# Column bias of the first attention layer: from TensorE matmuls into bank to a VectorE add at eviction, with a new order table

### Which function is being tuned?

```python
# layer 0
q, k, v = x @ Wq, ctx @ Wk, ctx @ Wv              # Wq 128x1024, Wk and Wv 256x1024
logits = einsum('bhqd,bhkd->bhqk', q, k) * 64 ** -0.5
col_bias = zeros((64, 64))
col_bias = col_bias.at[:, token_indices_A].set((-20 * (1 - mask_A))[:, None])
col_bias = col_bias.at[:, token_indices_B].set((-20 * (1 - mask_B))[:, None])
probs = softmax(logits + col_bias)
x = x + (einsum('bhqk,bhkd->bhqd', probs, v) @ Wo + bo)
# layers 1, 2, 3
xn = x * rsqrt(mean(x * x) + 1e-5) * norm_w
q, k, v = xn @ wq, ctx @ wk, ctx @ wv             # k and v: 4 heads of 8, each for 4 query heads
x = x + softmax(q k^T / sqrt(8)) v @ wo
```

### What does the change do?

- The bias matmuls, their tiles `BV` and `BI` and the 24 row copies that filled these are gone. A tile `bias` of 128x64 is built once by 16 small VectorE operations, from indices and masks that are loaded onto all partitions.
- In layer 0, VectorE adds the bias while it takes a unit from its bank to E (the bank is free after this), takes the maximum from E in SBUF, and GpSimd subtracts the maximum in place. Layers 1 to 3 keep their steps.
- The loads at the start come in another order: cin of group 1 moves ahead of the weights, wv comes in two halves, cin of group 2 comes before wq.
- All slots of the table are new, and `PERIOD` goes from 45.24 to 44.96.

```diff
-PERIOD = 45.24
+PERIOD = 44.96
-    "k": {0: (84.41, 59.32, 70.44, 94.24)},
+    "k": {0: (93.46, 67.8, 74.75, 101.09)},
-    "s": {0: (132.33, 133.47), 1: (167.69,), 2: (200.45,), 3: (233.29,)},
+    "s": {0: (140.31, 144.76), 1: (176.38,), 2: (207.52,), 3: (241.24,)},
-    "t": {0: (149.37, 151.52, 152.38, 152.81),
+    "t": {0: (155.48, 159.57, 160.88, 160.44),
-    "st": {0: (276.7,)},
+    "st": {0: (275.86,)},
...
         def sync_program(e):
             e.dma_start(cin[0][:, :, :], c_r[0]).then_inc(l_c[0].sem, 16)
-            for half in (slice(0, 512), slice(512, 1024)):
-                e.dma_start(wk0[:, :, half], wk_r[:, :, half]).then_inc(l_wk[half.start // 512].sem, 16)
-            e.dma_start(wv0[:, :, :], wv_r).then_inc(l_wv.sem, 16)
+            e.dma_start(cin[1][:, :, :], c_r[1]).then_inc(l_c[1].sem, 16)
+            halves = (slice(0, 512), slice(512, 1024))
+            for i, half in enumerate(halves):
+                e.dma_start(wk0[:, :, half], wk_r[:, :, half]).then_inc(l_wk[i].sem, 16)
+            for i, half in enumerate(halves):
+                e.dma_start(wv0[:, :, half], wv_r[:, :, half]).then_inc(l_wv[i].sem, 16)
             e.dma_start(xin[0][:, :, :], x_r[0]).then_inc(l_x[0].sem, 16)
+            e.dma_start(cin[2][:, :, :], c_r[2]).then_inc(l_c[2].sem, 16)
             e.dma_start(wq0[:, :], t["L0_xattn_Wq"]).then_inc(l_wq.sem, 16)
-            for i in range(1, 3):
-                e.dma_start(cin[i][:, :, :], c_r[i]).then_inc(l_c[i].sem, 16)
...
         def gpsimd_program(e):
+                elif kind == "sub":
+                    E3 = heads(E[s][u][:, :])
+                    w.wait_ge(d_max, ("max", g, l, u))
+                    e.tensor_tensor(E3, E3, wide(stat[s][u][:, 0:8]), ALU.subtract).then_inc(g_sub.sem, 1)
...
         def tensor_program(e):
-                    w.wait_ge(l_bias, 23)
-                    for b2 in range(2):
-                        for h2 in range(2):
-                            lo = 64 * h2
-                            e.matmul(bank[h2][64 * b2:64 * b2 + 64, :], BV[lo:lo + 64, 64 * b2:64 * b2 + 64],
-                                     BI[lo:lo + 64, :], start=True, stop=False, skip_group_check=True)
...
-                                                 start=False, stop=True, skip_group_check=True)
+                                                 start=True, stop=True)
...
         def vector_program(e):
+                if kind == "add":
+                    w.wait_ge(p_s, ("s", g, l, u // 2))
+                    if g >= NS:
+                        w.wait_ge(p_ev, ("pv", g - NS, 3, 0))
+                    e.tensor_tensor(heads(E[s][u][:, :]), heads(bank_of["scores", g, l, u][:, :]),
+                                    bias[:, :].rearrange("p (a k) -> p a k", a=1).to_broadcast([128, 8, 64]), ALU.add
+                                    ).then_inc(d_add.sem, 1)
+                elif kind == "max" and l == 0:
+                    w.wait_ge(d_add, ("add", g, l, u))
+                    if g >= NS:
+                        w.wait_ge(g_nrm, ("nrm", g - NS, 3, u))
+                    e.tensor_reduce(stat[s][u][:, 0:8], heads(E[s][u][:, :]), AX, ALU.max).then_inc(d_max.sem, 1)
```

More of the change, by code:

```diff
@@ L10 @@
 F32 = mybir.dt.float32
-BF16 = mybir.dt.bfloat16
 I32 = mybir.dt.int32
@@ L28 @@
 SCALE8 = float(np.float32(1.0) / np.sqrt(8).astype(np.float32))
-PERIOD = 45.24
+PERIOD = 44.96
 PE_TIME = {
     "cT": {0: (0,)},
-    "k": {0: (84.41, 59.32, 70.44, 94.24)},
[L38 to L42, removed]
-    "s": {0: (132.33, 133.47), 1: (167.69,), 2: (200.45,), 3: (233.29,)},
-    "t": {0: (149.37, 151.52, 152.38, 152.81),
[L45 to L53, removed]
+    "k": {0: (93.46, 67.8, 74.75, 101.09)},
+    "v": {0: (83.02, 108.23, 97.41, 110.89)},
+    "k3": {0: (105.2,)},
+    "v3": {0: (126.93,)},
+    "xT": {0: (104.55,)},
+    "q0": {0: (133.74, 137.19, 136.33, 135.47)},
+    "s": {0: (140.31, 144.76), 1: (176.38,), 2: (207.52,), 3: (241.24,)},
+    "t": {0: (155.48, 159.57, 160.88, 160.44),
+          1: (192.86, 194.82, 194.17, 193.73),
+          2: (222.91, 224.65, 222.42, 228.11),
+          3: (261.48, 261.04, 256.58, 257.02)},
+    "pv0": {0: (161.41, 163.5)},
+    "wo0": {0: (167.5,)},
+    "xt": {1: (172.86,), 2: (202.66,), 3: (235.9,)},
+    "q": {1: (174.8,), 2: (205.04,), 3: (238.33,)},
+    "pv": {1: (197.23,), 2: (231.45,), 3: (265.28,)},
+    "wo": {1: (200.06,), 2: (234.27,), 3: (268.27,)},
@@ L54 @@
 }
 ACT_TIME = {
[L56 to L75, removed]
+    "cT": {0: (1.59,)},
+    "k": {0: (95.38, 69.71, 78.98, 103)},
+    "v": {0: (86.77, 110.43, 99.38, 113.3)},
+    "k3": {0: (107.25,)},
+    "v3": {0: (128.52,)},
+    "xT": {0: (106.43,)},
+    "q0": {0: (134.79, 138.25, 137.65, 137.15)},
+    "exp": {0: (145.71, 150.92, 153.63, 151.74),
+            1: (180.81, 187.85, 183.78, 185.93),
+            2: (213.22, 211.89, 215.05, 220.73),
+            3: (255.84, 244.68, 246.05, 251.1)},
@@ L76 @@
+    "et": {0: (157.2, 160.27, 162.37, 161.88),
+           1: (193.56, 195.46, 194.85, 194.36),
+           2: (223.59, 225.35, 223.1, 229.64),
+           3: (262.17, 261.67, 257.69, 259.52)},
+    "pv0": {0: (162.86, 164.9)},
+    "x2": {1: (172.7,), 2: (201.86,), 3: (235.4,)},
+    "xt": {1: (173.27,), 2: (203.08,), 3: (236.36,)},
+    "q": {1: (175.42,), 2: (205.79,), 3: (239.08,)},
+    "pv": {1: (198.38,), 2: (232.6,), 3: (266.5,)},
 }
 DVE_TIME = {
[L78 to L93, removed]
@@ L94 @@
-    "wo0": {0: (161.39,)},
-    "ssq": {1: (167.41,), 2: (200.91,), 3: (232.8,)},
-    "wo": {1: (192.86,), 2: (227.89,), 3: (263.85,)},
+    "add": {0: (141.49, 143.93, 149.28, 146.82)},
+    "max": {0: (143.05, 145.95, 150.16, 148.19),
+            1: (177.49, 178.17, 180.14, 180.82),
+            2: (209.51, 208.63, 213.12, 216.73),
+            3: (248.13, 242.36, 243.04, 247.26)},
+    "sum": {0: (147.51, 151.63, 156.52, 154.55),
+            1: (182.87, 190.3, 184.79, 187.41),
+            2: (214.68, 219.17, 217.61, 221.74),
+            3: (257.47, 255.9, 249.5, 252.11)},
@@ L97 @@
+    "rcp": {0: (149.96, 153.66, 157.88, 156.32),
+            1: (184.24, 191.65, 187.21, 188.76),
+            2: (217.41, 220.26, 218.97, 223.87),
+            3: (258.82, 257.27, 250.87, 254.34)},
+    "wo0": {0: (171.28,)},
+    "ssq": {1: (174.82,), 2: (206.04,), 3: (238.92,)},
+    "sub": {1: (179.04, 182.18, 181.5, 183.55),
+            2: (211.55, 210.19, 213.99, 218.28),
+            3: (250.18, 243.92, 245.28, 248.81)},
+    "wo": {1: (200.94,), 2: (234.92,), 3: (269.69,)},
 }
 POOL_TIME = {
-    "xb": {0: (127.21,)},
@@ L100 @@
[L100 to L104, removed]
+    "xb": {0: (109.95,)},
+    "sub": {0: (143.81, 147.94, 152.08, 148.99)},
+    "nrm": {0: (151.04, 153.93, 158.15, 156.6),
+            1: (184.51, 191.93, 187.48, 189.88),
+            2: (217.68, 221.33, 219.25, 224.15),
+            3: (259.1, 257.54, 251.14, 254.61)},
@@ L105 @@
+    "ms": {1: (175.31,), 2: (210.63,), 3: (240.09,)},
 }
 SP_TIME = {
-    "cT": {0: (95.24,)},
-    "kr": {1: (130.98,), 2: (112.98,), 3: (167.22,)},
-    "xT": {0: (185.22,)},
-    "st": {0: (276.7,)},
+    "cT": {0: (51.27,)},
+    "kr": {1: (118.77,), 2: (174.8,), 3: (152.3,)},
+    "xT": {0: (208.33,)},
+    "st": {0: (275.86,)},
 }
@@ L176, in xattn_kernel @@
         wos = sb("wos", [128, 3, 128])
-        BV = sb("BV", [128, 128], BF16)
-        BI = sb("BI", [128, 512], BF16)
+        bias = sb("bias", [128, 64])
+        idx = sb("idx", [128, 4], I32)
+        iota = sb("iota", [128, 64])
+        mk = sb("mk", [128, 2])
+        idf = sb("idf", [128, 2, 4])
+        eq = sb("eq", [128, 4, 64])
         powers = sb("powers", [128, 2, NP])
@@ L216, in xattn_kernel @@
             for i, unit in zip(at, units):
-                held[i] = ("sub", g, l, unit)
+                held[i] = ("add" if l == 0 else "sub", g, l, unit)
                 bank_of["scores", g, l, unit] = banks[i]
@@ L229, in xattn_kernel @@
         l_ident = signal("l_ident", ["ident"], 16)
-        l_wq, l_wv = (signal(n, [n], 16) for n in ("l_wq", "l_wv"))
-        l_wk = [signal(f"l_wk{i}", [i], 16) for i in range(2)]
+        l_wq = signal("l_wq", ["l_wq"], 16)
+        l_wk, l_wv = ([signal(f"{n}{i}", [i], 16) for i in range(2)] for n in ("l_wk", "l_wv"))
         l_sm = signal("l_sm", range(17), 16)
-        l_b = signal("l_b", range(5), 16)
-        l_bias = signal("l_bias", range(24), 16)
+        l_b = signal("l_b", range(7), 16)
         l_x = [signal(f"l_x{s}", range(s, NG, NS), 16) for s in range(NS)]
@@ L239, in xattn_kernel @@
                 for l in range(3)]
-        g_zero = signal("g_zero", ["BV", "BI", "KB", *range(NVB)])
+        g_zero = signal("g_zero", ["KB", *range(NVB)])
         g_xb = signal("g_xb", of(POOL_ORDER, "xb"))
@@ L243, in xattn_kernel @@
         g_inv = signal("g_inv", of(POOL_ORDER, "ms"))
+        g_sub = signal("g_sub", of(POOL_ORDER, "sub"))
         g_nrm = signal("g_nrm", of(POOL_ORDER, "nrm"))
```

(80 more changed lines are left out.)

### What does the profiler show before the change?

One profiled execution on the slowest core, in us unless ns is written; L12 is line 12 of the kernel. 1 busy time (PEld: TensorE's weight loads), 2 busy tenths in 40 slices (PEclk: granted clock), 3 DMA queues, 4 the chain that ended last, 5 costly groups with the idle time before them and its releaser, 6 DMA issues.

```text
span 1539.8 us, 56680 instructions
## 1 busy us (share of the span) xinstructions
PE 1468.3 (95%) x24128; PEld 1177.8 (76%) x24128; DVE 1076.4 (70%) x2303; ACT 1105.1 (72%) x2529; POOL 644.1 (42%) x755
## 2 busy tenths in 40 slices
PE   6999999999999999999999999999999999999875
PEld 4777777877777777778777778777778877877754
DVE  2367777766777676776777776777776777777874
ACT  2567777777776777777777777777777777777764
POOL 3134444444444444444444444444444444444542
PEclk9999999999999999999999999999999999999985
DMA  4000000000000000000000000000010000000000
GB/s 140 20 22 22 24 25 23 15 24 24 24 25 16 20 23 24 24 26 12 24 24 24 25 26 13 23 24 25 24 26 13 23 25 25 18 18 16 12 13 8
DMA packets 56933, 36.92 MB, mean 24 GB/s; under 512 B 16874, under 2 KB 55786, under 8 KB 56682
## 3 DMA queue, kind: packets, MB, share of 16 engines
q1 hardware_dynamic: 56528, 33.24, 7.9%
q10 hardware_dynamic: 154, 0.07, 0.0%
HBM read 16.45 MB, written 4.19 MB: 13 GB/s over the span
## 4 chain that ended last, share of the span: by engine, by line
PE 93%; DVE 3%; issue 2%; ACT 1%; DMA 1%; POOL 0%; SPq 0%
PE bank L415 15%; PE bank L480 15%; PE bank L407 14%; PE bank L498 7%; PE bank L442 7%; PE bank L471 7%; PE bank L517 7%; PE bank L489 4%; PE bank L460 4%; PE bank L377 3%; PE bank L523 3%; PE bank L504 3%; PE bank L430 2%; PE bank L423 2%; PE bank L451 1%
## 5 line engine op out<-in xcount | busy, mean ns | idle before, releaser
L361 POOL TENSOR_TENSOR E<-E,st 128x512 f32<-128x512 f32 x512 | 529.4, 1042 | 671.7 <-DVE st L684 671.6
L671 DVE TENSOR_REDUCE st<-bank 128x8 f32<-128x512 f32 x512 | 334.8, 680 | 199.7 <-PE bank L471 132.4
L681 DVE TENSOR_REDUCE st<-E 128x8 f32<-128x512 f32 x512 | 334.4, 664 | 96.7 <-ACT E L593 95.7
L593 ACT ACTIVATE E<-E,inv 128x256 f32<-128x256 f32 x768 | 344.3, 511 | 60.1 <-DVE E L677 58.9
L677 DVE TENSOR_TENSOR E<-bank,st 128x512 f32<-128x512 f32 x512 | 338.0, 676 | 0.1
L598 ACT COPY E<-bank 128x512 f32<-128x512 f32 x512 | 296.5, 594 | 57.7 <-PE bank L480 57.3
L480 PE MATMUL bank<-ident,E 128*128 128x128 f32 x2048 | 299.7, 278 | 13.4 <-POOL E L361 12.7
L480 PEld LDWEIGHTS bank<-ident,E 128*128 128x128 f32 x2048 | 247.2, 144 | 58.2 <-POOL E L361 15.6
L415 PE MATMUL bank<-wv,cT 128*128 128x512 f32 x512 | 243.9, 599 | 0.1
L407 PE MATMUL bank<-cT,wk 128*128 128x256 f32 x1024 | 243.8, 382 | 0.0
L407 PEld LDWEIGHTS bank<-cT,wk 128*128 128x128 f32 x1024 | 186.5, 192 | 22.6 <-issue 1.9
(11 more groups left out here) (64 smaller groups left out, 1590.0 us busy)
## 6 DMA issues: line engine op xcount, KB each, us to landing
KB<-K SPq DMA_DIRECT2D x1536, 8.0 KB
cin<-in_ctx SPq DMA_DIRECT2D x32, 256.0 KB, 3.3
xin<-in_x SPq DMA_DIRECT2D x32, 128.0 KB, 2.2
out<-xN SPq DMA_DIRECT2D x32, 128.0 KB, 2.9
wk<-in_L_xattn_Wk SPq DMA_DIRECT2D x2, 512.0 KB, 5.8
wv<-in_L_xattn_Wv SPq DMA_DIRECT2D x1, 1024.0 KB, 9.5
wq<-in_L_xattn_Wq SPq DMA_DIRECT2D x1, 512.0 KB, 10.0
wo<-in_L_xattn_Wo SPq DMA_DIRECT2D x1, 512.0 KB, 5.2
```

The costliest lines, as they stand in the source:

```text
L361: e.tensor_tensor(E3, E3, wide(stat[s][u][:, 16:24]), ALU.mult).then_inc(g_nrm.sem, 1)
L593: m = e.activation(E[s][u][:, 256 * p:256 * p + 256], E[s][u][:, 256 * p:256 * p + 256], ACT.Exp, scale=inv[s][:, p:p + 1])
L671: e.tensor_reduce(stat[s][u][:, 0:8], heads(bank_of["scores", g, l, u][:, :]), AX, ALU.max).then_inc(d_max.sem, 1)
L681: e.tensor_reduce(stat[s][u][:, 8:16], heads(E[s][u][:, :]), AX, ALU.add).then_inc(d_sum.sem, 1)
```

### How long did it take before?

| What | Before |
|---|---|
| time, median of 3 (lowest to highest) | 1533.19 us (1532.54 to 1535.61) |
| the profiled execution: its time, its span | 1541.79 us, 1539.8 us |
| PE busy | 1468.3 us (95%) |
| DVE / ACT / POOL busy | 1076.4 us (70%) / 1105.1 us (72%) / 644.1 us (42%) |
| PE share of the chain that ended last | 93% |
| PE busy in 0 to 20 us | 7.02 us |
| PE busy in 20 to 40 us | 20.00 us |
| PE busy in 200 to 1400 us | 1176.0 us (390.60 + 390.13 + 395.29) |
| PE busy in 1400 to 1540 us | 107.83 us, granted clock 0.84 |
| landing of one 512 KB half of wk | 5.8 us after issue |

### Did it help?

Faster: a run takes 1.6% less time than it did.

The changed kernel takes 1509.63 us (1508.93 to 1511.18, 4 runs), against 1534.4 us for the kernel before in the same session. The ratio is 0.9838, with a 95% interval of 0.9819 to 0.9857: 1.6% faster, about 25 us. The profiled executions differ by more, 1507.5 us of span against 1539.8 us, because the profiled execution of before was slow for its kernel (1541.79 us, where its runs have a median near 1534 us). The profiles say where the time lies, and the waits in the profile of before are somewhat larger than in its usual execution.

The account below looks back on a forecast made before the run. TensorE, busy 95% of the span, was taken to bound the kernel. 1533.2 us less 14 for the bias matmuls and 4 for the loads, with zero for the other engines and the end, gave 1515 us, range 1502 to 1530.

Parts of the forecast that it names:

- The bias matmuls: Four bias matmuls ahead of each layer 0 score step leave TensorE: about 0.225 us a step, 64 steps, 14 us gained.
- The loads: At the start, group 1's context moves second in the queue; first key matmul at 9 to 10 us, 4 us gained.
- Costs nothing while their slack lasts: Work moved between VectorE and GpSimd is free; layer 0 subtractions add 133 us to GpSimd, 42% to about 51% busy.
- The step that failed: Steady part: TensorE idle only 24 us from 200 to 1400 us; new table covers the longer softmax, no gain counted.
- The forecast for the other side: GpSimd's added passes slow VectorE or arrive late; TensorE waits 0.7 us more per group, 22 us, 1537 us; slower: 0.07.

### Why was the prediction right, and what it left out?

The changed kernel took 1509.6 us where 1515 us was forecast, in the range and on the side that was forecast. The forecast added up 14 us for the bias matmuls that leave TensorE, 4 us for the new order of the loads, and nothing for the new table. Of the 25 us that were measured, the loads are 4 us, and the rest is shared by the two others, in parts that depend on which comes first: 10 us for the new way of the bias and then 11 us for the new table, or 4 us for the table and then 17 us for the bias. So the number was near because the size of the bias term was about right, and it fell short by the table's term. The causes:

- **The bias matmuls.** I took 0.225 us per score step from the gap between the starts of two neighbouring matmuls, and 14 us in all. Put back into the changed kernel alone, they cost 14.6 us (1524.25 against 1509.63 us; 13.5 us by the ratios to the kernel before, as the two were not run in one session). With the old table, all that the new way of the bias gave was 10 us (1530.5 to 1520.5 us). So the total was about right, its make-up was not: a score step became 0.17 us shorter, not 0.225 (1.27 against 1.10 us from start to start). The 64 score matmuls themselves take 1.10 us to the next step where no bias matmul stands ahead of them, and 1.03 us where one does, which fits that they now carry the delay of the change from 128x128 tiles. That makes 0.36 us in a group, 11.5 us in all; another 2.7 us came from fewer waits for issue. The Trainium skill, "TensorEngine Tiling (Array Packing)", Key Properties, says that changing the tiling mode drains TensorE. The trace agrees that a change costs time: a key step took 1.93 us between two score steps and 1.73 us between full-size steps.
- **The loads.** Forecast 4 us; with the new order of loads alone the kernel took 1530.5 us for 1534.7, 4 us less. The forecast had the first key matmul at 9 to 10 us, held up by the first half of wk, which had 256 KB more ahead of it. It came at 9.39 us, and TensorE lost 8.2 us instead of 13.0 us of the first 40, but that the time fits is luck. With the loads alone, with the same 256 KB ahead, that half landed 4.2 us after its issue and the first key matmul came at 6.14 us; TensorE lost 5.4 us of the first 40, and still only 4 us of these 7.6 us reached the time. The half took 4.2 and 4.5 us in the two kernels that have the new loads and the old bias, and 6.0 to 7.5 us in the four that build the new bias from indices and masks loaded onto all partitions. In these four ScalarE, whose queue issues those loads, also began its first work at 5.9 to 7.5 us instead of 3.0 us. Which of these small loads holds up wk was not tested.
- **GpSimd and VectorE.** "Costs nothing while their slack lasts" held: GpSimd went from 42% to 51% busy at 1043 ns for each subtraction, as forecast, its multiplications stayed at 1042 ns, and the kernel with the bias matmuls put back, but the new work on VectorE and GpSimd, still lost 14.6 us, of which 14.2 us are found on TensorE.
- **The step that failed: the new table, counted as zero.** I read 24 us of idle time in 1200 us as proof that nothing was left in the middle, and took the table only as what would keep the new steps from hurting. It was worth 11 us: the new bias and loads under the old table took 1520.5 us, and 1509.6 us under the new one. The 24 us were the thing to ask about. 23.9 us of them were waits in which TensorE waited for nothing the profile shows ("issue"), in or right behind runs of 160 to 200 short matmuls (64 of them in 1.03 us, 16 ns each). The new table interrupts these runs with steps of long matmuls: the issue waits fell from 27.8 to 5.5 us. Against this, each interruption adds changes of tile size; a group without waits is 0.54 us longer under the new table (44.98 against 44.44 us). That the run makes the waits is shown by one slot: with the second score step of the changed kernel moved back to follow the other short steps directly, the issue waits went to 22.6 us and the kernel to 1550.8 us. Not all of this rise is the waits; TensorE also waited 0.52 us for VectorE in each group.
- **Table and bias are not independent.** The table was worth 4 us with the old bias (1530.5 to 1526.3) and 11 us with the new one (1520.5 to 1509.6). The traces show 4.6 us of this difference at the start: with the old bias and its 24 row copies, the first output step of layer 0 came at 52.91 us under the old table and 60.91 us under the new one, and with the new bias at 54.67 and 58.05 us. How the middle and the last groups share in it stays open.
- **The forecast for the other side** was that late GpSimd passes would hold up TensorE by 0.7 us in each group. TensorE's waits for GpSimd were 11.4 us for 12.7 us, so it did not happen.

What the wait is, the rows of TensorE do not say, but the DMA records do. The profile lists 16 KB packets on a queue that it names "instruction", in every profiled kernel exactly one for 256 instructions of TensorE (191 for 48885 before, 189 for 48378 after). Each of the 131 issue waits between 150 and 1400 us, in the eight profiled kernels, ended 1.20 to 1.61 us after one of these packets had landed. So TensorE waited for its own instructions, which a run of short matmuls uses up faster than they arrive: at 16 ns for a matmul and its weight load, 256 instructions last 2.1 us (an estimate), and from the start of a packet to the end of a wait it took 2.2 to 3.0 us. This is read from numbers and times that agree; no run changed the supply of instructions alone. A long run has not always a wait (with the second score step moved back, the eighth to the eleventh group had none), and which groups are hit stays open.

### What carries over to other kernels?

Where the bottleneck engine shows small idle times with no releaser, look at what it ran just before them, and at when packets of the "instruction" queue landed: a long run of very short instructions is a cost, and an order that sets long instructions between them can be worth more than instructions saved. Count both sides of a move: what a step costs more between steps of another tile size (0.1 to 0.2 us here), and the wait that the moved step had covered; here one moved step cost 41 us, and two moved steps 18 us. To cost matmuls that go, take the start to start of the whole step with and without them, not the gap between two of its parts.

### What did the runs show of the hardware that was not expected?

- 64 matmuls of 64x64 tiles take 0.93 us when bf16 matmuls on tiles of the same size follow (626.68 to 627.61), and 1.10 us between steps of other tile sizes (608.22 to 609.32): the neighbours set part of a step's price.
- The 16 KB packets of the "instruction" queue came about 8 us apart, one for 256 instructions of TensorE, and where short matmuls used these up at 8 ns each, it stood still for 0.2 to 2.0 us at a time, 24.8 us in all between 150 and 1400 us of the kernel before.
- Kernels with over 20 us of issue waits spread by 5 to 13 us in their runs (1528.26 to 1533.36; 1516.9 to 1524.31; 1529.22 to 1540.41; 1545.12 to 1557.57), those with 5 to 8 us of them under the new table by 1 to 2 us (1508.93 to 1511.18; 1525.57 to 1526.6; 1523.61 to 1525.63). The kernel before with two steps moved, with 8.0 us of issue waits, spread by 6 us. This would fit waits that differ from execution to execution, but only one execution of each kernel was traced, so it is not shown.
- A slot of the order that moved one step by less than 3 us in each group cost 41 us in all, more than the whole change had brought.
